# ELU's subtraction as a GpSimd pass, its two comparisons as one VectorE instruction, and a pipeline without a loop

## What was changed

The subtraction moves from VectorE to GpSimd, as exp(x) * 1 + (-1), without the minimum; VectorE then makes max(min(exp(x) - 1, 0), x) in one instruction that reads the bank. The GpSimd steps get places in its list. All 39 turns are written out for every engine, so every awaited value is a constant, and the small copies (on VectorE ahead of each maximum and each norm's moments, on GpSimd ahead of `c_bias`) are gone.

```diff
-def run_turns(eng, body):
-    for t in range(FIRST_LOOPED):
-        body(Turn(t))
-    with eng.Fori(FIRST_LOOPED, LAST_LOOPED + 2 - UNROLL, UNROLL) as t:
-        for k in range(UNROLL):
-            body(Turn(t + k, looped=True))
-    for t in range(LAST_LOOPED + 1, UNITS + LAST_LAG):
+def run_turns(body):
+    for t in range(UNITS + LAST_LAG):
         body(Turn(t))
...
+            def c_elu_less(s, h):                       # GpSimd
+                pool.wait_ge(elu_exp3, s.n * H - (H - 1 - h))
+                pool.tensor_scalar(elu3[:, h % 2, :], elu3[:, h % 2, :], 1.0, -1.0, ALU.mult, ALU.add)\
+                    .then_inc(elu_low3, 1)
+            def d_elu_less(s):
+                pool.wait_ge(elu_exp4, s.n)
+                pool.tensor_scalar(elu4[:, :], elu4[:, :], 1.0, -1.0, ALU.mult, ALU.add).then_inc(elu_low4, 1)
...
                 u.at(7, rstd, norm4)
+                u.at(6, d_elu_less)
+                u.at(5, c_elu_less, 0)
                 u.at(6, d_output_low)
+                u.at(5, c_elu_less, 1)
                 u.at(3, b_second_half)
+                u.at(5, c_elu_less, 2)
                 u.at(5, c_head_low, 0)
                 u.at(7, shift, norm4)
+                u.at(5, c_elu_less, 3)
                 u.at(6, d_relu_low)
...
-                nc.vector.tensor_copy(att.tick[:, :], eps_c[:, 0:1])    # in top; likewise in moments, c_top
...
-            def c_elu_low(s, h):                        # VectorE
-                dve.wait_ge(elu_exp3, s.n * H - (H - 1 - h))
-                nc.vector.tensor_scalar(elu3[:, h % 2, :], elu3[:, h % 2, :], 1.0, 1.0, ALU.min, ALU.subtract)\
-                    .then_inc(elu_low3, 1)
             def c_elu(s, h):
...
-                nc.vector.tensor_tensor(h_s[:, h, :, :, :].rearrange("p c b n -> p (c b n)"),
-                                        (bank_c0, bank_c1)[h % 2][:, :], elu3[:, h % 2, :], ALU.max)\
-                    .then_inc(h_made, 1)
+                nc.vector.scalar_tensor_tensor(h_s[:, h, :, :, :].rearrange("p c b n -> p (c b n)"),
+                                               elu3[:, h % 2, :], 0.0, (bank_c0, bank_c1)[h % 2][:, :],
+                                               ALU.min, ALU.max).then_inc(h_made, 1)
...
-                nc.vector.tensor_tensor(flat(o_s), bank_d0[:, :], elu4[:, :], ALU.max).then_inc(o_made, 1)
+                nc.vector.scalar_tensor_tensor(flat(o_s), elu4[:, :], 0.0, bank_d0[:, :], ALU.min, ALU.max)\
+                    .then_inc(o_made, 1)
```

More of the change, by code:

```diff
@@ L80, with __init__ @@
 class Stage:
-    def __init__(self, n, looped):
+    def __init__(self, n):
         self.n = n
-        self.last = not looped and n == UNITS
+        self.last = n == UNITS
         self.before = n - 1
         self.two_before = n - 2
-        self.again = looped or n > 1
-        self.third = looped or n > 2
+        self.again = n > 1
+        self.third = n > 2
 class Turn:
-    def __init__(self, t, looped=False):
-        self.t, self.looped = t, looped
+    def __init__(self, t):
+        self.t = t
     def has(self, lag):
-        return self.looped or 0 <= self.t - lag < UNITS
+        return 0 <= self.t - lag < UNITS
     def at(self, lag, step, *which):
         if self.has(lag):
-            step(Stage(self.t + (1 - lag), self.looped), *which)
+            step(Stage(self.t + (1 - lag)), *which)
 LAST_LAG = 7
-UNROLL = 3
-FIRST_LOOPED = LAST_LAG + 2
-LAST_LOOPED = FIRST_LOOPED + (UNITS - 1 - FIRST_LOOPED) // UNROLL * UNROLL - 1
-def run_turns(eng, body):
-    for t in range(FIRST_LOOPED):
-        body(Turn(t))
-    with eng.Fori(FIRST_LOOPED, LAST_LOOPED + 2 - UNROLL, UNROLL) as t:
-        for k in range(UNROLL):
-            body(Turn(t + k, looped=True))
-    for t in range(LAST_LOOPED + 1, UNITS + LAST_LAG):
+def run_turns(body):
+    for t in range(UNITS + LAST_LAG):
         body(Turn(t))
@@ L149, in build @@
         half_c = sb("half_c", [P, G])
-        tick = sb("tick", [P, G])
         fb2_bc = sb("fb2_bc", [P, D])
@@ L188, in __init__ @@
                 self.bias = sb(f"{name}_bias", [P, 2, G])
-                self.tick = sb(f"{name}_tick", [P, 1])
                 self.e1 = sb(f"{name}_e1", [P, G, P])
@@ L262, in build @@
         bias3 = sb("bias3", [P, G, 2, H])
-        tick3 = sb("tick3", [P, 1])
         z3 = sb("z3", [P, G, H, P])
@@ L414, in turn @@
                 u.at(7, store)
-            run_turns(sp, turn)
+            run_turns(turn)
             sp.wait_ge(stored, 16 * UNITS)
@@ L479, in c_bias @@
                     pool.wait_ge(x3_biased, s.before)
-                pool.tensor_tensor(tick[:, :], zero_c[:, :], eps_c[:, :], ALU.add)
                 pool.tensor_tensor(x3_b[:, bass.ds(s.before % 2 * G, G), :], x3[:, :, :],
@@ L599, in _ @@
                                pattern=[[-1, P]], channel_multiplier=1).then_inc(made, 1)
-            run_turns(pool, turn)
+            run_turns(turn)
         @block.tensor
@@ L873, in _ @@
             pe.wait_ge(made, 5)
-            run_turns(pe, turn)
+            run_turns(turn)
         @block.scalar
@@ L1112, in _ @@
             act.dma_start(b2_bc, over_rows(b2)).then_inc(b2_in, 16)
-            run_turns(act, turn)
+            run_turns(turn)
         @block.vector
@@ L1172, in moments @@
                 dve.wait_ge(norm.averaged, s.n * 2 - 1)
-                nc.vector.tensor_copy(norm.tick[:, :], eps_c[:, 0:1])
                 for b in range(G):
@@ L1253, in c_top @@
                 dve.wait_ge(scored3, s.n * G - (G - 1 - b))
-                nc.vector.tensor_copy(tick3[:, :], eps_c[:, 0:1])
                 for h in range(H):
@@ L1404, in turn @@
                 u.at(4, moments, norm2)
-                u.at(6, d_elu_low)
                 u.at(6, d_elu)
@@ L1414, in turn @@
                 u.at(3, attend_out, 0)
-                u.at(5, c_elu_low, 0)
                 u.at(5, c_elu, 0)
-                u.at(5, c_elu_low, 1)
                 u.at(3, weigh, att1)
@@ L1421, in turn @@
                 u.at(2, a_sum)
-                u.at(5, c_elu_low, 2)
                 u.at(5, c_elu, 2)
-                u.at(5, c_elu_low, 3)
                 u.at(2, statistics, norm0)
@@ L1475, in _ @@
             dve.wait_ge(adj_made, 4)
-            run_turns(dve, turn)
+            run_turns(turn)
 def kernel(x, adj, L0_gnn_W, L0_gnn_a_src, L0_gnn_a_dst, L1_gnn_W, L1_gnn_a, L2_gnn_W, L2_gnn_b,
```

## What the kernel has to compute

```python
def _gat_heads(x, adj, W, a):
    Wh = jnp.einsum('bnf,hfo->bhno', x, W)
    e = f1[:, :, :, None] + f2[:, :, None, :]          # from Wh and a
    e = jnp.where(e > 0, e, LEAKY_ALPHA * e)
    e = jnp.where(adj[None, None] > 0, e, NEG_INF)
    return jnp.einsum('bhnm,bhmo->bhno', softmax(e), Wh)

h = jax.nn.elu(_gat_heads(enc_inputs, adj, W_heads, a_heads))
h = jnp.transpose(h, (0, 2, 1, 3)).reshape(B, N, -1)
out = _gat_heads(h, adj, W_out[None], a_out[None])[:, 0]
out = jax.nn.elu(out)
ffn = jnp.maximum(out @ w1 + b1, 0.0) @ w2 + b2
y = ffn + out                                           # then a layer norm with gamma and beta
```

## The kernel as it stood

| | before |
|---|---|
| time of three runs, us | 1203.33 median, 1201.56 to 1206.48 |
| span of the profiled execution, us | 1199.7 (granted TensorE clock 0.982 on average) |
| TensorE matmul, weight load busy, us | 1061.5 (88%), 997.0 (83%) |
| VectorE busy, us | 1044.0 (87%), 4504 instructions |
| ScalarE busy, us | 846.6 (71%) |
| GpSimd busy, us | 744.0 (62%), 976 instructions |
| busy in the stretch 400 to 700 us | TensorE 284.23, VectorE 278.34, ScalarE 229.83, GpSimd 200.19 |
| the small copies ("tick") on VectorE, us in all | 23.0 + 13.4 + 8.6 = 45.0 (320 of them) |
| VectorE's subtracting pass of the second ELU | 32 x 428 ns = 13.7 us |
| chain that ended last, by engine | VectorE 43%, TensorE 32%, issue 10%, GpSimd 7%, ScalarE 6% |

### One profiled run, no edit

How to read it: one execution, slowest core, us unless ns; L and a number is a source line. 1 busy time by engine, 2 the same in 40 slices (tenths; PEclk the granted TensorE clock), 3 DMA queues, 4 the chain that set the end, 5 groups by cost and what they waited for, 6 DMA issues and landing times.

```text
span 1199.7 us, 26460 instructions
## 1 busy us (share of the span) xinstructions
PE 1061.5 (88%) x7936; PEld 997.0 (83%) x7936; DVE 1044.0 (87%) x4504; ACT 846.6 (71%) x2153; POOL 744.0 (62%) x976
## 2 busy tenths in 40 slices
PE   3468999999999999999999999999999999999863
PEld 2358988898998888988998888899888899988752
DVE  3978899999999989989998998999999999998641
ACT  3236777777787777777877877777777777777652
POOL 2345666666766666767666666667666667666542
PEclk9989999999999999999999999999999999999995
DMA  7000001000000000000000000000000000000000
GB/s 232 17 19 19 19 18 28 28 28 22 8 27 27 27 27 27 27 27 0 27 27 27 27 27 27 27 6 21 27 27 27 27 28 19 18 11 10 10 10 18
DMA packets 40384, 32.09 MB, mean 27 GB/s; under 512 B 2528, under 2 KB 40032, under 8 KB 40160
## 3 DMA queue, kind: packets, MB, share of 16 engines
q1 hardware_dynamic: 39712, 30.55, 8.4%
q10 hardware_dynamic: 576, 0.52, 0.2%
HBM read 22.68 MB, written 8.39 MB: 26 GB/s over the span
## 4 chain that ended last, share of the span: by engine, by line
DVE 43%; PE 32%; issue 10%; POOL 7%; ACT 6%; DMA 1%; DVEq 0%; POOLq 0%; SPq 0%; ACTq 0%
PE bank_c L617 12%; PE bank_d L617 7%; DVE x L1182 5%; PE bank_a L617 5%; DVE p L1280 4%; DVE norm_stats L1168 4%; PE bank_b L617 3%; DVE z L1121 3%; POOL norm_rstd L434 3%; DVE att_neg_max L1143 3%; DVE att_neg L1137 2%; DVE bias L1273 2%; DVE att_p L1156 2%; DVE h_s L1298 2%; DVE conv_l L1229 2%
## 5 line engine op out<-in xcount | busy, mean ns | idle before, releaser
L494 POOL TENSOR_TENSOR h_l<-h_s,h_h 128x512 fp32r<-128x512 f32 x128 | 162.9, 1285 | 87.8 <-ACT h_h L980 87.8
L617 PE MATMUL bank_c<-p_t,proj 128*128 128x128 f32 x1024 | 142.2, 282 | 9.0 <-DVE h_s L1298 7.6
L617 PEld LDWEIGHTS bank_c<-p_t,proj 128*128 128x128 f32 x1024 | 123.7, 191 | 22.4 <-DVE h_s L1298 20.5
L955 ACT COPY proj<-bank_c 128x344 f32<-128x344 f32 x192 | 85.0, 443 | 78.6 <-PE bank_c L617 75.9
L434 POOL TENSOR_TENSOR norm_rstd<-norm_var_eps,half_c 128x2 f32<-128x2 f32 x160 | 121.8, 761 | 10.3
L488 POOL TENSOR_TENSOR p<-p,rsum 128x512 f32<-128x512 f32 x64 | 66.6, 1041 | 93.3 <-DVE rsum L1286 93.3
L1168 DVE BATCH_NORM_STATS2 norm_stats<-norm_y 128x6 f32<-128x256 f32 x320 | 119.7, 415 | 2.5
L1280 DVE SCALAR_TENSOR_TENSOR p<-e 128x128 f32<-128x128 f32 x256 | 92.4, 413 | 20.5 <-ACT e L962 20.5
L1182 DVE TENSOR_SCALAR x<-norm_y,norm_moments,norm_rstd 128x256 f32<-128x256 f32 x192 | 100.1, 561 | 11.3 <-POOL norm_rstd L434 11.3
L617 PE MATMUL bank_c<-wh_h,xt_l 128*128 128x344 f32 x384 | 100.9, 344 | 7.2 <-ACT proj L955 4.2
L961 ACT ACTIVATE e<-z,bias 128x128 f32<-128x128 f32 x256 | 100.6, 393 | 3.8 <-DVE bias L1273 1.7
(11 more groups left out here) (171 smaller groups left out, 3615.7 us busy)
## 6 DMA issues: line engine op xcount, KB each, us to landing
xt_s<-x_t_in_dram SPq DMA_DIRECT2D x64, 128.0 KB, 2.2
x<-x_in_dram SPq DMA_DIRECT2D x32, 256.0 KB, 3.1
out_dram<-result SPq DMA_DIRECT2D x32, 256.0 KB, 3.1
proj<-ah_in_dram SPq DMA_DIRECT2D x1, 1024.0 KB, 9.6
e<-wh_in_dram SPq DMA_DIRECT2D x4, 256.0 KB, 7.4
h_s<-wo_in_dram SPq DMA_DIRECT2D x1, 1024.0 KB, 8.0
p<-w_t_in_dram SPq DMA_DIRECT2D x1, 512.0 KB, 10.4
p_t<-ff_in_dram SPq DMA_DIRECT2D x2, 256.0 KB, 5.5
```

The lines of the kernel that those rows point to most:

```text
L494: pool.tensor_tensor(h_l[:, h, :, :, :], h_s[:, h, :, :, :], h_h[:, h, :, :, :].bitcast(F32), ALU.subtract).then_inc(h_lo, 1)
L617: last = nc.tensor.matmul(dst, left, right, start=(k == 0), stop=(k == len(pairs) - 1 and not open_end))
L955: nc.scalar.copy(proj3[:, b, third * FILL:(third + 1) * FILL], bank_c1[:, 0:FILL]).then_inc(head_proj_kept, 1)
```

## Expected

In-order engines were taken as nearly full, with TensorE's 1.8 us idle a turn bounding any gain. Waits of about 2 and 1 us, less nearly all of that, were netted at 0.5 us over 32 turns: 16 us, 1219 us, range 1165 to 1262.

## Measured

The edit cost 12.8% of the run time.

| | before | after |
|---|---|---|
| median time, us | 1203.45 (1201.56 to 1206.48) | 1357.6 (1356.18 to 1358.74) |
| ratio, 95% interval | | 1.1283 (1.1269 to 1.1297) |
| span of the profiled execution, us | 1199.7 | 1354.4 |
| mean time between two stores in the steady part, us | 34.07 | 38.88 (816.49 over 21 turns; single turns 38.4 to 39.6) |
| VectorE busy, us | 1044.0 (87%) | 982.6 (73%) |

What follows compares the result with a forecast made beforehand.

Steps and rivals of the forecast that it cites:

- Writing out the turns brings nothing: Whole turn loop: writing the turns out should bring nothing, as two turns already written out also take 34.0 us each.
- The prices of the instructions: ELU work: GpSimd's five passes 0.6 to 1.0 us each, some 4 us a turn; VectorE's combined comparison about 686 ns.
- The place of the loss: Feed-forward matmuls awaiting GpSimd's low parts: about 2 us more TensorE wait a turn, about 1 us at the second.
- Against that I set back nearly all of the 1.8 us of idle time: TensorE's steady turn: nearly all of its 1.8 us idle time was credited against the added waits.
- The sum itself: Per-turn total: about 2 and about 1 us added, nearly all of 1.8 us credited, net given as 0.5 us.
- the set-off: TensorE's steady turn: the credit of nearly all of its 1.8 us idle time against the added waits.
- VectorE's relief: VectorE, each turn: ELU passes of 2.1 and about 0.43 us and copies of 1.4 us go; relief given as 3.7 us.
- nearly full: Steady stretch, 400 to 700 us: all in-order engines called nearly full, TensorE busy 284.23 and VectorE 278.34 of 300 us.
- the two turns of 34.0 us: Behind the first store: two turns, taken as already written out, last (264.0 - 196.0) / 2 = 34.0 us each.

## Afterwards

### Why the forecast had the direction and missed the size

The kernel takes 1357.6 us against 1203.45, 4.8 us more a turn; the forecast was 1219 us, at most 1262. The main cause: GpSimd works its list in order, and the change set its new passes in front of work that TensorE waits for. The second ELU's pass stands behind two norms, head 0's pass stands ahead of the low part of the second ELU's output, and head 3's ahead of the low part of the feed-forward's inner result. The feed-forward matmuls need both low parts. TensorE, in order as well and busy in nearly all of its turn, now stands idle 2.5 us a turn for the first and 1.4 us for the second, 3.9 of the 4.8 us, in waits that were not there before.

- **Writing out the turns brings nothing: right, as far as was tried.** With all ELU passes back on VectorE, but the turns written out and the small copies gone, the kernel took 1206.34 us beside 1202.7 for the one before.
- **The prices of the instructions: right.** GpSimd's pass was put at 0.6 to 1.0 us and takes 620 ns; the combined comparison was put at the maximum's 686 ns and takes 683.
- **The place of the loss: right; its size too low.** About 2 and about 1 us of TensorE's waiting a turn were forecast at the two feed-forward matmuls; 54.4 and 30.2 us in 22 turns are 2.5 and 1.4 us of idle time. From start to start of the matmuls, in a turn of 38.38 us against one of 34.22 us with all passes on VectorE, the delays are 2.8 and 1.7 us, of which 0.4 us is won back elsewhere in the turn. The order was shown to matter by moving three passes in GpSimd's list, with the same work: 1271.02 us in place of 1357.6.
- **"Against that I set back nearly all of the 1.8 us of idle time": this step failed.** TensorE stood idle 1.8 us a turn before the change, most of it in a wait for the low part of the convolution, `conv_l`, and the relief of VectorE was to pay that back. It paid nothing back: that wait was 30.1 us in 22 turns before and is 30.5 after. With the passes left out altogether, so that VectorE keeps all of the relief and GpSimd gets nothing, VectorE's busy time between 400 and 700 us fell from 278.34 to 257.65 us. Yet the kernel took 1197.0 us beside 1202.37 for the one before, and a turn 33.85 us: 0.35 us less than with the passes on VectorE, not 1.8. VectorE's busy share of 93% was no measure of what its time was worth.
- **The sum itself was wrong.** 2 and 1 less 1.8 is 1.2 us a turn and not the 0.5 that was carried to 1219 us; the forecast's own terms gave some 1242 us. Without the set-off they would have given 3 us a turn, some 1300 us. The set-off, the slip in the sum and the low sizes all pulled the forecast the same way, down.
- **A term was missing.** The forecast left TensorE's clock out. In 11 of 21 steady turns the granted clock fell to half (0.50, the level of 1.2 GHz) in a stretch that began within 2 us of the end of the longer wait, a little before it in two of them, and such a turn took some 39.3 us in place of 38.4: 0.5 us a turn on average. Turns without it add up from their parts: 34.2 us with all passes on VectorE, 2.4 more with the heads' passes alone on GpSimd (1284.39 us in all), 1.75 more with the second ELU's alone (1259.79 us), 38.35 in sum. With either part alone, the granted clock between 400 and 700 us stayed at 1.00; with both it was 0.96. That the wait brings the drop is read from where it stands in the trace, and wasn't tried by itself.
- **Smaller slips, on which the outcome does not hang.** VectorE's relief by the forecast's terms (2.1, 0.43 and 1.4 us) is 3.9 us a turn and not 3.7. ScalarE and GpSimd, busy 229.83 and 200.19 of 300 us, were not nearly full. Of the two turns of 34.0 us that were taken as written out, the second ends at a store of the loop.

Why VectorE's relief did not reach the wait for `conv_l` can be read, though it wasn't tried. The timeline of the changed kernel, ahead of the longer of the two such waits in a turn (start us, duration us, instruction, idle before and what ended it):

```profile
708.37 1.30 POOL L435 TENSOR_TENSOR x_b<-x,beta_bc 128x512 f32<-128x512 f32 x1
708.46 1.22 DVE L1110 SCALAR_TENSOR_TENSOR att_neg_max<-att_neg 128x2 f32<-128x2 f32 x1
...
709.62 1.29 POOL L401 TENSOR_TENSOR xt_l<-xt_s,xt_h 128x512 fp32r<-128x512 f32 x1
...
709.72 1.28 DVE L1116 SCALAR_TENSOR_TENSOR att_bias<-proj,att_neg_max 128x2 f32<-128x2 f32 x2
...
711.20 0.68 DVE L1195 TENSOR_TENSOR conv_l<-bank_b,conv_h 128x512 fp32r<-128x512 f32 x1
...
711.93 0.74 PE L585 MATMUL bank_b<-w_h,conv_l 128*128 128x256 f32 x4 [1.03 <-DVE conv_l L1195]
```

VectorE's list has two operations on 128x2 elements ahead of `conv_l`. The first takes 1.22 us and the second's pair 1.28, where such an operation can take 0.16, and they end within about 0.1 us of GpSimd's operations beside them, neither of which is a moved pass. By this reading the wait hangs on where those operations fall, not on how much VectorE has to do in a turn.

### What to carry to other kernels

Before work is moved to another in-order engine, write down what stands before and behind the new place in that engine's list, and who waits for it: a pass of 620 ns, moved alone, cost 1.75 us a turn, since it stood behind two norms in GpSimd's list and at the head of the chain that TensorE waits for. A busy share is no price: take the waits of the engine that bounds the turn one by one, and credit a relief only to a wait whose last releaser it moves. Leaving the moved work out altogether is a cheap way to see about how much such a change can win; here it was 0.5%.

### What the hardware showed

Small VectorE operations with two SBUF inputs can last until the GpSimd operation beside them ends. One group in the kernel before, in the changed kernel, and in the kernel with the turns written out, the copies gone and all ELU passes on VectorE (line, engine, operation, tiles, shapes and count | busy us, mean ns of one | idle us before):

```profile
L1143 DVE SCALAR_TENSOR_TENSOR att_neg_max<-att_neg 128x2 f32<-128x2 f32 x96 | 35.8, 373 | 3.3
```
```profile
L1110 DVE SCALAR_TENSOR_TENSOR att_neg_max<-att_neg 128x2 f32<-128x2 f32 x96 | 76.4, 796 | 3.3
```
```profile
L1105 DVE SCALAR_TENSOR_TENSOR att_neg_max<-att_neg 128x2 f32<-128x2 f32 x96 | 60.0, 625 | 3.3
```

The same operation takes 0.16 us at the least and 1.2 at the most, and its mean went from 373 to 796 ns. GpSimd's new passes are not all of the reason: without them, with the turns written out and the copies gone, it is 625 ns already. So VectorE's busy time fell by 61.4 us (1044.0 to 982.6), where 126.7 us of passes and copies were taken from it (68.0 and 13.7 us of passes, 45.0 of copies); this group alone took 40.6 back, 24.2 of them without any of the new passes. In one turn of the changed kernel, such an operation ran from 722.69 to 723.89 us and GpSimd's making of the output's low part from 722.61 to 723.87. The Trainium skill, page "SBUF — State Buffer", section "SBUF: two separate sides", says that the port pair which VectorE and GpSimd share is an exclusive lock, and that a VectorE operation with two SBUF inputs blocks fully while a GpSimd operation that reads SBUF holds it; the trace agrees, with these ends.

Not expected either: a wait of TensorE of 2.47 us, in a turn in which it is busy for some 34 of 39 us, was followed in one turn by a stretch of lower granted clock (0.69, 0.50 and 0.95 in the three windows of 2 us from 685 to 691 us), and a wait of the same 2.47 us in the next turn was not: there the clock stayed at 1.00.
